# Layer norm of a graph attention kernel: statistics moved from VectorE to ScalarE and GpSimd, and five more pair sums

**Profile.** One profiled execution on the slowest core, in us unless ns is written; L12 is line 12 of the kernel. 1 busy time (PEld: TensorE's weight loads), 2 busy tenths in 40 slices (PEclk: granted clock), 3 DMA queues, 4 the chain that ended last, 5 costly groups with the idle time before them and its releaser, 6 DMA issues. The chain is left out here.

```text
span 1127.5 us, 16670 instructions
## 1 busy us (share of the span) xinstructions
PE 997.5 (88%) x6482; PEld 673.3 (60%) x6482; DVE 881.2 (78%) x1200; ACT 423.3 (38%) x524; POOL 767.7 (68%) x509
## 2 busy tenths in 40 slices
PE   4999999799999870893699999999999999997993
PEld 2466666566666540893555566666665667765751
DVE  5976874777777811994878899999999999987932
ACT  5145563655565112002133443443333333322252
POOL 7838969999996174003755688888888777776232
PEclk9999999899999895897699999999999999999997
DMA  8539898888989975994987899999999999998242
GB/s 345 179 125 351 319 391 321 320 323 321 336 334 318 320 225 123 275 256 149 366 278 223 271 298 287 335 342 311 311 341 306 363 328 365 327 361 256 56 113 93
DMA packets 117486, 317.43 MB, mean 282 GB/s; under 512 B 11141, under 2 KB 61317, under 8 KB 113312
## 3 DMA queue, kind: packets, MB, share of 16 engines
q0 software_dynamic: 49376, 171.59, 46.0%
q1 hardware_dynamic: 57200, 109.91, 30.1%
q10 hardware_dynamic: 10832, 34.87, 8.0%
HBM read 272.04 MB, written 51.97 MB: 287 GB/s over the span
## 5 line engine op out<-in xcount | busy, mean ns | idle before, releaser
L929 POOL DMA_INDIRECT near<-seq_scratch,rec x271 | 289.7, 1069 | 115.6 <-issue 74.7
L1044 DVE TENSOR_TENSOR near<-near,weight_ps 128x2048 f32<-128x2048 f32 (+1 forms) x163 | 307.5, 1921 | 1.1
L252 POOL TENSOR_TENSOR adj_in<-adj_in,number 128x4096 f32<-128x4096 f32 x32 | 283.3, 8918 | 31.8 <-DMA adj_in<-in_adj_dram 31.7
L1218 PE MATMUL accT<-identf,near 128*128 128x128 f32 x1760 | 235.6, 279 | 41.5 <-DVE near L1044 40.7
L1218 PEld LDWEIGHTS accT<-identf,near 128*128 128x128 f32 x1760 | 210.5, 144 | 90.2 <-DVE near L1044 49.0
L528 PE MATMUL seq_ps<-w_hi,xT_hi 128*128 128x352 f16 (+1 forms) x736 | 230.4, 322 | 7.5 <-DVE w_lo L328 7.2
L528 PE MATMUL seq_ps<-w_lo,xT_hi 128*128 128x352 f16 (+1 forms) x736 | 230.1, 321 | 0.0
L1246 PE MATMUL z_ps<-w_out_hi,hT_hi 128*128 128x512 f16 x512 | 194.0, 379 | 0.0
L1246 PE MATMUL z_ps<-w_out_lo,hT_hi 128*128 128x512 f16 x512 | 194.0, 379 | 0.0
L355 DVE MAX8 cand<-adj_in 128x8 f32<-128x1024 f32 x128 | 147.3, 1212 | 22.0 <-POOL adj_in L252 21.7
L531 PE MATMUL seq_ps<-w_hi,xT_lo 128*128 128x352 f16 (+1 forms) x736 | 157.3, 321 | 0.0
(11 more groups left out here) (190 smaller groups left out, 1145.9 us busy)
## 6 DMA issues: line engine op xcount, KB each, us to landing
adj_in<-in_adj_dram SPq DMA_DIRECT2D x32, 2048.0 KB, 9.5
seq_scratch<-blank SPq DMA_DIRECT2D x32, 520.0 KB, 11.9
xin<-in_x_dram ACTq DMA_DIRECT2D x32, 512.0 KB, 9.6
near<-seq_scratch SPq DMA_DIRECT2D x8, 2048.0 KB, 11.3
seq_scratch<-seq ACTq DMA_DIRECT2D x28, 520.0 KB, 8.7
near<-seq_scratch,rec POOLq DMA_INDIRECT x271, 6.8
stage<-in_L_gnn_W_seq_dram SPq DMA_DIRECT2D x8, 512.0 KB, 10.8
stage<-in_L_gnn_W_out_dram SPq DMA_DIRECT2D x1, 4096.0 KB, 25.3
```

Of the source, the lines that this page charges most:

```text
L252: pool.tensor_tensor(adj_in[:, t % ADJS, :], adj_in[:, t % ADJS, :], number[:, :], ALU.mult).then_inc(is_numbered, 1)
L929: pool.indirect_dma_start(near[:, n % RING, :], None, seq_d, bass.IndirectOffsetOnAxis(ap=rec[:, TILES[i], s:s + 1].bitcast(U32), axis=0), ...
L1044: dve.tensor_tensor(rows, rows, weight[:, i % 2, s:s + count, :].rearrange("p s (h o) -> p s h o", o=1).broadcast_to([P, count, HEADS, DH] ...
L1218: mm = pe.matmul(accT[:, par, c, :], near[:, ring(i, u[0]), c * P:(c + 1) * P], identf[:, :], start=(j == 0 and c % 4 == 0), stop=(j == le ...
```

**Old kernel.**

| | us |
|---|---|
| median of 3 runs (1126.12 to 1129.14) | 1126.86 |
| profiled execution, its own time | 1129.21 |
| span in the profile | 1127.5 |
| busy: TensorE (matmul) | 997.5 |
| busy: VectorE | 881.2 |
| busy: ScalarE | 423.3 |
| busy: GpSimd | 767.7 |

**Computes.**

```python
seq = (x @ W_seq).reshape(N, H, DH)
score1 = einsum('nhd,d->hn', seq, a1); score2 = einsum('nhd,d->hn', seq, a2)
scores = leaky_relu(score1[:, :, None] + score2[:, None, :], 0.2)
scores = scores + (1.0 - adj)[None, :, :] * MASK_VAL
attn = softmax(scores, axis=-1)
hidden = einsum('hij,jhd->ihd', attn, seq).reshape(N, D_IN)
y = x + elu(hidden @ W_out + b_out)
out = (y - mean(y)) / sqrt(var(y) + 1e-5)
```

**Patch.** For all tiles but the last four, the row sum comes out of VectorE's last addition (`accum_out`), ScalarE computes the negative mean and, by one Square pass with an accumulator, the variance, and GpSimd multiplies the negative mean with the inverse root. VectorE's statistics (`norm`) and its shift (`shift_by_mean`) remain for the last four tiles. GpSimd's `root` stands one gather later, and ScalarE's order within a tile is changed. Tiles of 11 and 12 slots get two pair sums instead of one, the tile of 18 one instead of none. `SUM_LAG` is 4, `NT` is 32, `SUMS` is the number of steps counted per tile on `y_step`.

```diff
-    pairs = min((k - 2) // 2, 2) if k <= 10 else int(k <= 14)
+    pairs = min((k - 2) // 2, 2) if k <= 12 else 1
...
+    SQUARED = NT - SUM_LAG
+    ROOT_D = sqrt(D)
...
             def root(i):
                 q = i % 4
-                pool.wait_ge(y_step, SUMS * i + SUMS)
-                pool.tensor_tensor(var[:, q:q + 1], mv[:, q, 1:2], tiny[:, :], ALU.add).then_inc(var_ready, 1)
+                if i < SQUARED:
+                    pool.wait_ge(squared, i + 1)
+                else:
+                    pool.wait_ge(y_step, SUMS * i + SUMS)
+                pool.tensor_tensor(var[:, q:q + 1], variance[:, q:q + 1] if i < SQUARED else mv[:, q, 1:2], tiny[:, :], ALU.add).then_inc(var_ready, 1)
...
                 pool.tensor_tensor(rstd[:, q:q + 1], var[:, q:q + 1], half[:, :], ALU.pow).then_inc(root_ready, 1)
+                if i < SQUARED:
+                    pool.wait_ge(root_ready, i + 1)
+                    pool.tensor_tensor(shift[:, q:q + 1], less_mean[:, q:q + 1], rstd[:, q:q + 1],
+                                       ALU.mult).then_inc(y_ready, 1)
...
-                if n == RING + BASE[roots + ROOT_LAG] - 1:
+                if n == RING + BASE[roots + ROOT_LAG]:
                     root(roots)
...
             def add_negative(i):
...
-                dve.scalar_tensor_tensor(yi, e[:, par, :], 1.0, yi, ALU.min, ALU.add).then_inc(y_step, 1)
+                if i >= SQUARED:
+                    dve.scalar_tensor_tensor(yi, e[:, par, :], 1.0, yi, ALU.min, ALU.add).then_inc(y_step, 1)
+                    return
+                if i >= 4:
+                    dve.wait_ge(fin_ready, i - 3)
+                dve.scalar_tensor_tensor(yi, e[:, par, :], 1.0, yi, ALU.min, ALU.add,
+                                         accum_out=row_total[:, i % 4:i % 4 + 1]).then_inc(y_step, SUMS)
...
                     if s == min(ADD_SLOT + 1, K - 2) and i >= SUM_LAG:
                         add_negative(i - SUM_LAG)
-                    if s == min(ADD_SLOT + 2, K - 2):
-                        if i >= SUM_LAG:
-                            norm(i - SUM_LAG)
-                        if i >= SUM_LAG + 1:
-                            shift_by_mean(i - SUM_LAG - 1)
...
             for i in range(NT - SUM_LAG, NT - 2):
-                shift_by_mean(i - 1)
+                if i - 1 >= SQUARED:
+                    shift_by_mean(i - 1)
                 add_negative(i)
                 norm(i)
...
+            def square(i):
+
+                q, yi = i % 4, y[:, i % STAGE, :]
+                act.wait_ge(y_step, SUMS * i + SUMS)
+                act.activation(less_mean[:, q:q + 1], row_total[:, q:q + 1], ACT.Copy, scale=-1.0 / D).then_inc(mean_ready, 1)
+                act.activation(less_part[:, q:q + 1], row_total[:, q:q + 1], ACT.Copy,
+                               scale=-1.0 / (D * ROOT_D)).then_inc(mean_ready, 1)
+                act.wait_ge(mean_ready, 2 * i + 2)
+                if i:
+                    act.wait_ge(squared, i)
+                act.activation(squares[:, :], yi, ACT.Square, bias=less_part[:, q:q + 1], scale=1.0 / ROOT_D,
+                               accum_out=variance[:, q:q + 1]).then_inc(squared, 1)
...
-                if i + 1 < NT:
-                    exponent(i + 1)
                 if i >= 1:
                     low(i - 1)
                 if i >= 2:
                     read(i - 2, 0)
+                if i + 1 < NT:
+                    exponent(i + 1)
+                if i >= 2:
+                    seed(i - 1, 0)
+                if i >= SUM_LAG:
+                    square(i - SUM_LAG)
                 if i >= FINISH_LAG:
                     finish(i - FINISH_LAG)
-                if i >= 2:
-                    seed(i - 1, 0)
```

More of the change, by code:

```diff
@@ L760, in gather_and_finish @@
         mv = sb("mv", [P, 4, 2], F32)
+        row_total = sb("row_total", [P, 4], F32)
+        less_mean = sb("less_mean", [P, 4], F32)
+        less_part = sb("less_part", [P, 4], F32)
+        variance = sb("variance", [P, 4], F32)
+        squares = sb("squares", [P, D], BF16)
         var = sb("var", [P, 4], F32)
@@ L860, in gather_and_finish @@
         y_ready = sem("y_ready")
+        mean_ready = sem("mean_ready")
+        squared = sem("squared")
         root_ready = sem("root_ready")
```

**Forecast.** The prediction took GpSimd's unbroken gather issue as the bound: +7 to +10 us for the multiply, 2 to 4 us off for the first tiles, -1 us for pair sums, about +5 us in all: 1131.5 us, range 1119 to 1139.

**Outcome.** Run time went up by 1.1%.

The changed kernel takes 1139.53 us (median of 4 runs, 1135.99 to 1143.7), the kernel before 1126.49 us in the same comparison: ratio 1.0109, 95% interval 1.0086 to 1.0133. It is slower by about 13 us.

What follows compares the result with a forecast made beforehand.

Steps and rivals of the forecast that it cites:

- GpSimd's unbroken issue sequence sets when the tail begins: Gather stage, about 650 us to the 18-slot tile's last gather: GpSimd issues without pause, so its sequence times the tail.
- The multiply with its handover takes 0.3 to 0.45 us a tile, +7 to +10 us: GpSimd's added one-column multiply, in about 22 tiles of the unbroken sequence; estimated from a like addition of 0.385 us.
- A quicker VectorE gives back 2 to 4 us in the first tiles: First tiles: with less VectorE work the unbroken gather sequence starts earlier, taking 2 to 4 us off.
- some 40 had been worked out: VectorE's work: about 1.7 us less per tile, against five pair sums of 1.22 us, some 40 us off.
- The pair sums count for -1 us: Five groups of transposes spared on TensorE, about 0.9 us each; only the 18-slot tile's, behind the final gather, counts.
- ScalarE has room: Gather stage: ScalarE is busy under half the time, so it can take the squaring pass.
- the forecast of +5 us: Whole kernel: net slowdown of about 5 us, to 1131.5 us; chance of slower 0.50.
- The strongest way to the other side: Multiply costs only 0.2 us, freed VectorE removes TensorE and GpSimd stalls: about 1119 us; chance of faster 0.25.

**Why the prediction had the direction right and the size too small.**

The main cause of the outcome is the one-column multiply that the change puts on GpSimd. With the shift moved back to VectorE and everything else of the change kept, the kernel took 1121.69 us, ratio to before 0.996; with a multiply that nothing reads put on GpSimd beside it, 1139.4 us, ratio 1.0124, as slow as the changed kernel with 1139.53 us and 1.0109. With the shift on ScalarE, so that neither GpSimd nor VectorE does it, it took 1126.72 us, ratio 1.0017. In the changed kernel the multiply costs 17 to 18 us; without it the rest of the change gains about 5.

*GpSimd's unbroken issue sequence sets when the tail begins.* Right. From 650 to 1000 us GpSimd of the changed kernel never waits for the transposes by more than 0.3 us, VectorE's wait for gathers grew from 1.9 to 16.3 us, and one added GpSimd instruction per tile whose result nothing reads slowed even the kernel before, to 1133.52 us, ratio 1.0061 (1.0044 to 1.0078). Of the waits of GpSimd beyond the usual 0.3 us in the kernel before, some 24 us from the fifth tile on, all but about 4 lie ahead of 650 us.

*The multiply with its handover takes 0.3 to 0.45 us a tile, +7 to +10 us.* This is the step that failed, by size. It was taken from the mean length of a like addition, 0.385 us, which already held time lost to VectorE (undisturbed it takes 0.20 us), and no longer gap was counted ahead of the issue behind it. On the timeline the interval from the end of the power (the instruction ahead of the multiply) to the next issue grew from about 0.2 to 0.80 us, so 0.6 us a tile; over 25 tiles 15 us, over all 28 17 us. The multiply's own 0.19 us is the smaller part; the gap ahead of the next issue went from 0.2 to 0.53 us. Why that gap is longer behind the multiply, and whether the multiply or its wait for the power makes it so, was not settled.

How much of those 17 us reaches the time is not fixed. In the kernel before, an unread multiply lengthened the intervals by as much and cost only about 7 us (1133.52 us): its trace shows GpSimd losing 7 us less to VectorE's instructions with two operands in SBUF, and waiting 3 us less. In the kernel with the shift on VectorE, the unread multiply made GpSimd lose 10 us more to them and wait 8 us less, which nearly cancels. So that 28 times 0.6 us agrees with the 17 to 18 us measured is in part luck.

*A quicker VectorE gives back 2 to 4 us in the first tiles.* The sign was right; size and place were off. Without GpSimd's multiply, the shift on VectorE, the change gains about 4.5 us (0.4%, interval 0.2 to 0.6%). The gathers from the fifth to the 17th tile took 185.1 us instead of 188.0, those from there to the 18-slot tile 286.1 instead of 289.8: the gain is spread over the stage. In that kernel GpSimd lost 26.4 us instead of 36.5 to VectorE's two-input instructions; why fewer of them met was not settled. With the multiply there is no such gain: the changed kernel is about 6 us slower than the kernel before with an unread multiply added. VectorE lost 33 us of work, where some 40 had been worked out.

*The pair sums count for -1 us.* Alone they measured 1.0011 (0.9994 to 1.0029), and undoing them in the changed kernel left it at 1137.81 us, 1.0103. No effect that these runs could tell from zero, and 1 us is less than they resolve.

*ScalarE has room.* Right: its 42 us of added work are still there in the kernel of 1121.69 us.

So with the prices found in these kernels the sum is about +17 - 4.5 = +12.5 us, and +13 was measured; the forecast of +5 us took the multiply at half its price. The measured 1139.53 us lies half a microsecond above the upper end of the range given, 1139, which is less than the runs scatter (1135.99 to 1143.7). The strongest way to the other side, in which the multiply costs only its 0.2 us and the time falls to about 1119 us, did not come about; without the multiply the kernel came near it, 1121.69 us.

What stays open: the four runs of the changed kernel lie at 1136 and at 1143 us, two each, and the trace is of one at 1136. It shows 6.8 us of the 13 us as span (2.3 us less ahead of the last gather of the fifth tile, 8.2 more from there to that of the 18-slot tile, 0.8 more behind it), and nothing of what separates the two. That first part ends between 550.2 and 554.3 us in all eight traces, with no order by what was changed, so single traces differ by some 4 us for reasons outside the change.

**What to carry to other kernels.**

An engine that issues transfers without a pause is a bottleneck even when it is 68% busy: price an added instruction by the time from the end of the one ahead of it to the start of the next issue, not by its own length, and measure it in the kernel that it will stand in: the same multiply cost 7 us beside VectorE's old work and 17 to 18 us beside the lighter one. Work taken from an engine that is 97% busy gained only 0.4% here, because another engine's sequence stood right behind it, and one tiny instruction per tile on that engine cost four times as much. Before a helper operation is placed, ask which engine has real gaps in that stretch; here it was VectorE (1121.69 us) or ScalarE (1126.72 us), and not GpSimd (1139.53 us), whose row of 0.19 us looked cheap.

**What the runs showed of the hardware.**

A pair sum of VectorE, which reads two operands from SBUF (the on-chip memory), holds up GpSimd's gather issues as well as its small additions, if it is already running when they start. GpSimd and then VectorE in the changed kernel:

```profile
893.81 1.93 POOL L938 DMA_INDIRECT near<-seq_scratch,rec  x1 [0.30 <-issue]
896.05 0.99 POOL L938 DMA_INDIRECT near<-seq_scratch,rec  x1 [0.30 <-issue]
```

```profile
893.67 1.22 DVE L1067 TENSOR_TENSOR near<-near 128x1024 f32<-128x1024 f32 x1
894.80 1.22 DVE L1077 SCALAR_TENSOR_TENSOR stage<-stage 128x1024 f32<-128x1024 f32 x1
```

The gather that starts during the pair sum takes 1.93 us instead of 0.99, and ends 0.85 us after it: it looks as if it did its work only once the pair sum was done (893.67 + 1.22 = 894.89). The last addition, which has two operands in SBUF too and began while the gather was under way, did not hold it up any further.

What decides is which of the two starts first. Of the 242 gathers from the fifth to the 18-slot tile of the changed kernel, 40 started with 0.25 to 1.2 us of a pair sum or a last addition left to run: they took what was left plus 0.86 to 0.98 us, so 1.13 to 1.97 us. The 44 that were under way first, and during which such an instruction began, took 0.99 to 1.09 us, like those that met none. The kernel before shows the same: 26 gathers took what was left plus 0.86 to 0.90 us, and 25 that were under way first took 0.99 to 1.06 us.

In the gather stretch of the kernel before, about 36.5 of the 37.6 us that GpSimd's instructions took above their undisturbed lengths fall to those that overlap a pair sum or a last addition of VectorE. The Trainium skill, SBUF — State Buffer, section Who interferes with whom, says that a VectorE instruction with two SBUF inputs contends with a GpSimd instruction that reads SBUF; the trace agrees for the addition (1.01 instead of 0.20 us, begun while a pair sum ran, in the kernel with the unread multiply beside the shift on VectorE). That page infers that such an instruction leaves the generation of DMA descriptors alone; GpSimd's gather instructions here, whose row numbers lie in SBUF, were stalled, and the measurement decides.
